# Order of TensorE's last pair in each group, the place of the sums of squares, the gate and the lows, the x loads and the last output tile in a Mamba-2 layer kernel

### Which function is being tuned?

```python
xn = layernorm(x)
proj = xn @ in_proj_w.T                      # z (gate), x, B, C, dt
hs, B, C = silu(conv(x, B, C))
y = intra-chunk(C, B, decay, hs) + inter-chunk(C, carried state) + D * hs
g = y * silu(z)
g = g * rsqrt(mean over the group of g * g + eps) * norm_w
s = g @ out_w.T                              # sum over the 8 groups
out = x + s * silu(ffn(xn))
```

### Which lines change?

- Group end: behind the last pair's second state product PE ran `intra` half 0, the second projection of z, `inter` half 0, and, at the beginning of the next group, `intra` half 1. Now it runs the projection, then `intra` half 0, `intra` half 1, `inter` half 0. In the last group the order is as before.
- The last pair's gate for half 0 moves from POOL to DVE; one low part of the out weights moves from DVE to POOL; POOL's wait for DVE's low parts moves behind the seventh pair's second sum of squares.
- Behind the last group POOL adds the last sum of squares ahead of all `rest` operations (before: behind two tiles' rest), and takes the power (`norm`) behind three tiles' rest, not five.
- The last output tile is made in two halves of 256 columns in two banks, each with its own two DVE operations and its own store.
- Prologue: four x tiles are loaded ahead of `wdt` (before: one), its high and low parts are made later; the fourth base product goes ahead of the transposes `hT`, and each `ffn` product waits for its own half of hwT.

```diff
@@ prologue
-                 + [("base", m, FF_BANKS[m]) for m in range(3)]
+                 + [("base", m, FF_BANKS[m]) for m in range(4)]
                  + [("hT", f, f) for f in range(2)]
-                 + [("base", 3, FF_BANKS[3])]
-            sp.dma_start(xin[:, 0, :], d["x"][0]).then_inc(s_x[0], 16)
-            sp.dma_start(wdt[:, :], d["wdt"]).then_inc(s_wd, 16)
-            for m in range(1, NC):
+            for m in range(NC):
                 sp.dma_start(xin[:, m, :], d["x"][m]).then_inc(s_x[m], 16)
+                if m == 3:
+                    sp.dma_start(wdt[:, :], d["wdt"]).then_inc(s_wd, 16)
...
             def ffn_(m):
+                pe.wait_ge(s_hw, 1 + m // CH)
                 if m == 0:
-                    pe.wait_ge(s_hw, 2)
...
@@ mixer, gpsimd
-        OW_POOL = 5
+        OW_POOL = 6
...
                 if not first:
+                    need(pool, ow_lo_dve, g, NP - OW_POOL, 1)
                     add_sq(g, NP - 1, 0, 1)
                     add_sq(g, NP - 1, 1, 1)
...
                     if p + 1 == NP:
-                        gate(g, p, 0)
-                        need(pool, ow_lo_dve, g, NP - OW_POOL)
+                        low_out(g, OW_OWN + 1)
                     if p:
                         add_sq(g, p - 1, 1)
...
+            need(pool, ow_lo_dve, G, NP - OW_POOL, 1)
             add_sq(G, NP - 1, 0, 1)
+            add_sq(G, NP - 1, 1, 1)
             pool.wait_ge(fin_in[0], 32)
-            for m in range(2):
-                rest(m)
-            add_sq(G, NP - 1, 1, 1)
-            for m in range(2, 5):
+            for m in range(3):
                 rest(m)
             norm(G, 1)
-            for m in range(5, NC):
+            for m in range(3, NC):
                 rest(m)
@@ mixer, tensor
+            def output_halves(g, m):
+
+                need(pe, g_lo, g, m + 2)
+                need(pe, out_added, g, 2)
+                for f in range(2):
+                    cols = slice(f * HID // 2, (f + 1) * HID // 2)
+                    for p in range(NP):
+                        for i, (gt, wt) in enumerate(split_terms(g_high(m)[:, p * P:(p + 1) * P], g_low(p, m),
+                                                                 ow_high(p), ow_low(p))):
+                            mm = pe.matmul(bank(f)[:, cols], gt, wt[:, cols], start=p == 0 and i == 0,
+                                           stop=p == NP - 1 and i == 2)
+                    did(mm, out_made if f else half_made)
...
                 if not first:
-                    intra(g, NP - 1, 1, 1)
                     output(g, 0, 1)
...
-                    if not more:
+                    if last and not more:
                         intra(g, p, 0)
                     if more or not last:
                         project(g, 5 + 2 * p, 1)
+                    if not more and not last:
+                        intra(g, p, 0)
+                        intra(g, p, 1)
                     if not more:
                         inter(g, p, 0)
...
-            for m in range(1, NC):
+            for m in range(1, NC - 1):
                 output(G, m, 1, True)
                 if m == 3:
                     variance(G, 1)
+            output_halves(G - 1, NC - 1)
@@ mixer, vector
                 low_first(g, slice(FRONT if last else 0, NP - 1), 1)
-                if last:
-                    low_out(g, OW_POOL)
                 combine(g, NP - 1, 0)
-                for p in range(OW_POOL + last, NP - 1):
+                gate_last(g, 0)
+                for p in range(OW_POOL, NP - 1):
                     low_out(g, p)
...
+            m = NC - 1
+            dve.wait_ge(fin_rest[0], 2 * NC)
+            dve.wait_ge(fin_st[1][0], 16 * (m // 2))
+            for f in range(2):
+                cols = slice(f * HID // 2, (f + 1) * HID // 2)
+                part = slice(HALF + cols.start, HALF + cols.stop)
+                if f:
+                    need(dve, out_made, G, NC, 1)
+                else:
+                    dve.wait_ge(half_made[0], 1)
+                dve.wait_ge(fin_add[0], m - 1)
+                did(dve.scalar_tensor_tensor(acc[:, part], bank(f)[:, cols], rs[:, m:m + 1],
+                                             g2_end[:, m, cols], ALU.mult, ALU.mult), out_added)
+                need(dve, out_added, G - 1, m + 1 + f)
+                dve.tensor_tensor(th[:, part], acc[:, part], oacc[:, m, cols], ALU.add).then_inc(fin_add[0], 1)
```

More of the change, by code:

```diff
@@ L191, in _ @@
                 pool.memset(iot[:, e:e + 1], float(e)).then_inc(s_const, 1)
-            pool.wait_ge(s_hi, 1)
-            pool.tensor_tensor(wdtl[:, :], wdt[:, :], wdth[:, :], ALU.subtract).then_inc(s_lo, 1)
             for b, hb in enumerate(LN_PARTS):
@@ L200, in _ @@
                     pool.tensor_tensor(shift[:, hb], shift[:, hb], rstd[:, hb], ALU.mult).then_inc(s_rstd, 1)
+            pool.wait_ge(s_hi, 1)
+            pool.tensor_tensor(wdtl[:, :], wdt[:, :], wdth[:, :], ALU.subtract).then_inc(s_lo, 1)
             pool.wait_ge(s_hi, 2)
@@ L315, in hi @@
                 act.copy(dst[:, :], src[:, :]).then_inc(s_hi, 1)
-            hi(0, wdth, wdt, s_wd)
             def scaled(m):
@@ L327, in _ @@
                     scaled(m + 1)
+                if m == 3:
+                    hi(0, wdth, wdt, s_wd)
                 made(act, "x", m)
@@ L620, in mixer @@
         g_hi, g_lo = sem("g_hi", NC + 1), sem("g_lo", NC + 1)
-        front_hi, front_lo = sem("front_hi"), sem("front_lo")
+        front_hi, front_lo, half_made = sem("front_hi"), sem("front_lo"), sem("half_made")
         out_made, out_added = sem("out_made", NC), sem("out_added", NC)
@@ L761, in _ @@
             sp.dma_start(x_end, d["x"].rearrange("m p f -> p m f")).then_inc(fin_in[0], 16)
-            for m in range(NC):
+            for m in range(NC - 1):
                 sp.wait_ge(fin_add[0], m + 1)
                 sp.dma_start(d["out"][m], th[:, sl(m % 2)]).then_inc(fin_st[m % 2][0], 16)
-            for i in range(2):
-                sp.wait_ge(fin_st[i][0], 16 * NC // 2)
+            for f in range(2):
+                cols = slice(f * HID // 2, (f + 1) * HID // 2)
+                sp.wait_ge(fin_add[0], NC + f)
+                sp.dma_start(d["out"][NC - 1][:, cols], th[:, HALF + cols.start:HALF + cols.stop])\
+                    .then_inc(fin_st[1][0], 16)
+            sp.wait_ge(fin_st[0][0], 16 * NC // 2)
+            sp.wait_ge(fin_st[1][0], 16 * NC // 2 + 16)
         @block.gpsimd
@@ L1398, in combine, with gate_last @@
                 did(dve.tensor_tensor(y[:, h, old], bank(7)[:, old], y[:, h, old], ALU.add), y_done)
[L1400 to L1404, removed]
+            def gate_last(g, h, back=0):
+                need(dve, y_done, g, 2 * NP - 1 + h, back)
+                need(dve, z_done, g, 2 * NP - 1 + h, back)
+                need(dve, gated, g, 2 * NP - 2 + h, back)
+                did(dve.tensor_tensor(gT[:, NP - 1, sl(h)], y[:, h, :], zb[:, (NP - 1) % 2, sl(h)], ALU.mult), gated)
             def low_out(g, p):
@@ L1446, in group @@
                     combine(g, NP - 1, 1, 1)
-                    gate_last(g, 1)
+                    gate_last(g, 1, 1)
                     low_g(g, 3, 1)
@@ L1515, in _ @@
             combine(G, NP - 1, 1, 1)
-            gate_last(G, 1)
+            gate_last(G, 1, 1)
             low_g(G, 3, 1, FRONT)
```

### What did one profiled run look like?

How to read it: one execution, slowest core, us unless ns; L and a number is a source line. 1 busy time by engine, 2 the same in 40 slices (tenths; PEclk the granted TensorE clock), 3 DMA queues, 4 the chain that set the end, 5 groups by cost and what they waited for, 6 DMA issues and landing times.

```text
span 1652.9 us, 28825 instructions
## 1 busy us (share of the span) xinstructions
PE 1632.0 (99%) x9912; PEld 1368.3 (83%) x9912; DVE 1357.7 (82%) x2231; ACT 1176.1 (71%) x2464; POOL 1004.3 (61%) x745
## 2 busy tenths in 40 slices
PE   7999999999999999999999999999999999999997
PEld 6788888888888888888888888888888888888886
DVE  7779984899849998499876998589984999849996
ACT  5379963799638994499836897379963899549981
POOL 3058861588516884188823787158861688417887
PEclk9999999999999999999999999999999999999999
DMA  3252321222122221223113222132212222122231
GB/s 128 81 199 81 101 66 50 92 96 91 52 83 90 84 84 40 102 90 97 53 39 122 90 92 70 38 110 96 91 52 79 91 86 84 39 102 78 95 136 52
DMA packets 78401, 140.58 MB, mean 85 GB/s; under 512 B 18096, under 2 KB 20144, under 8 KB 77104
## 3 DMA queue, kind: packets, MB, share of 16 engines
q1 hardware_dynamic: 78256, 138.73, 25.4%
HBM read 132.41 MB, written 6.30 MB: 84 GB/s over the span
## 4 chain that ended last, share of the span: by engine, by line
PE 72%; DVE 7%; ACT 6%; issue 5%; POOL 4%; DMA 0%; ACTq 0%; DVEq 0%; POOLq 0%
PE ps L913 38%; PE ps L942 14%; PE ps L1024 6%; PE ps L1035 5%; PE ps L1013 5%; PE ps L999 3%; ACT lm L1137 2%; DVE acc L1317 2%; POOL sqa L805 1%; ACT lm L1145 1%; DVE gT_r L1421 1%; DVE lm L1384 1%; PE ps L981 1%; POOL gT L796 1%; POOL lm L789 1%
## 5 line engine op out<-in xcount | busy, mean ns | idle before, releaser
L913 PE MATMUL ps<-xnT_hi_r,wh 128*128 128x512 f32 x1128 | 464.1, 411 | 0.3 <-PEq L48 0.3
L913 PE MATMUL ps<-xnT_hi_r,wl 128*128 128x512 f32 x1128 | 441.8, 392 | 0.0
L913 PE MATMUL ps<-xnT_lo_r,wh 128*128 128x512 f32 x1128 | 440.2, 390 | 0.0
L1137 ACT ACTIVATE lm<-cb,sTg 128x128 f32<-128x128 f32 x1024 | 325.7, 392 | 115.4 <-PE ps L942 115.0
L781 POOL TENSOR_TENSOR xdl<-xdt,sTg 128x512 f32<-128x512 f32 x128 | 161.2, 1260 | 279.9 <-issue 210.0
L1317 DVE SCALAR_TENSOR_TENSOR acc<-ps,cpar,acc 128x1023 f32<-128x1023 f32 (+2 forms) x213 | 272.7, 1280 | 26.0 <-ACT acc L1117 21.0
L913 PEld LDWEIGHTS ps<-xnT_hi_r,wl 128*128 128x128 f32 x1128 | 211.7, 188 | 48.1
L775 POOL TENSOR_TENSOR wl<-wraw,wh 128x512 fp32r<-128x512 f32 x140 | 181.4, 1296 | 107.0 <-ACT wh L1110 107.0
L913 PEld LDWEIGHTS ps<-xnT_hi_r,wh 128*128 128x128 f32 x1128 | 212.5, 188 | 38.0 <-issue 1.9
L913 PEld LDWEIGHTS ps<-xnT_lo_r,wh 128*128 128x128 f32 x1128 | 212.9, 189 | 37.2
L805 POOL TENSOR_TENSOR sqa<-sqa,sqb 128x512 f32<-128x512 f32 x112 | 189.3, 1693 | 81.0 <-ACT sqb L1150 65.3
(11 more groups left out here) (215 smaller groups left out, 3061.3 us busy)
## 6 DMA issues: line engine op xcount, KB each, us to landing
cb<-cum_rows SPq DMA_DIRECT2D x128, 512.0 KB, 3.8
wraw<-wt_in SPq DMA_DIRECT2D x144, 256.0 KB, 3.3
ow<-owt_in SPq DMA_DIRECT2D x8, 2048.0 KB, 7.7
xin<-x_in SPq DMA_DIRECT2D x8, 256.0 KB, 4.9
ffn_factor<-ff SPq DMA_DIRECT2D x8, 256.0 KB, 2.0
xnT_lo<-ffn_factor SPq DMA_DIRECT2D x1, 2048.0 KB, 8.8
xnT_hi<-x_in SPq DMA_DIRECT2D x1, 2048.0 KB, 15.3
out<-th SPq DMA_DIRECT2D x8, 256.0 KB, 2.0
```

The costliest lines, as they stand in the source:

```text
L913: mm = pe.matmul(bank(proj_bank(n, h)), wt[:, n % 3, k * P:(k + 1) * P], xt[:, k, sl(h)], start=i == 0, stop=i == 3 * KT - 1)
L1137: i = act.activation(lm[:, 2 * h + a, chunk(c)], cb[:, a, chunk(cc)], ACT.Relu, bias=sT[:, 0, cc, 2 * p + a:2 * p + a + 1], scale=-1.0)
```

### What were the times without the change?

| | |
|---|---|
| median of three, us | 1653.59 |
| the profiled execution's own time, us | 1654.57 |
| its span, us | 1652.9 |
| PE / DVE / ACT / POOL busy, share of the span | 99% / 82% / 71% / 61% |
| granted TensorE clock, mean | 0.999 |
| chain that ended last: PE, DVE, ACT, POOL | 72%, 7%, 6%, 4% |
| first transpose of x on PE starts, us | 8.51 |
| DVE idle before the statistics of x tile 1 (wait for its load), us | 0.83 |
| last product of the last output tile starts on PE, us | 1646.45 |
| store of a 256 KB output tile, from issue to landing, us | 2.0 |

### What was predicted before the run?

PE, 99% busy and in program order, was taken to bound the kernel; group ends 1.4, tail 4.8, second x tile 0.6 and hs wait 0.4 sum to 7.2 us saved, so 1646.4 us, range 1643.8 to 1649.8.

### What happened to the run time?

The kernel needs nearly the same time, 0.16% more.

| | before | changed |
|---|---|---|
| median, us | 1654.05 (22 runs) | 1656.97 (22 runs) |
| ratio to before, 95% interval | | 1.0016 (1.0011 to 1.0022) |
| span of the profiled execution, us | 1652.9 | 1655.5 |
| period of a group (from the second variance to the seventh, over 5), us | 196.74 | 197.23 |
| from the seventh variance to the end of the span, us | 229.4 | 227.7 |

The changed kernel is 0.16% slower: about 2.7 us by the ratio, 2.6 us in the two spans. The time was predicted 7.2 us the other way.

The account below looks back on a forecast made before the run.

Parts of the forecast that it names:

- I take 0.2 us off per end, 1.4 us in all: Seven group ends: joining two intra halves in one PE run (1.97 us, one alone 1.09) saves about 0.2 us each.
- the late y of half 0: Group ends: half 0's y comes about a microsecond later and pushes back the chain to the variance products.
- one POOL sum fewer beside DVE's lows: Group ends: one sum fewer there pulls the variance chain forward, against the later y; no size of its own.
- the prediction's 0.25: Group ends before the change: POOL's last sum is 0.25 us late, from a 0.48 us variance start against 0.23 dense.
- strongest way to the other side: Late y delays lows, gate and last sum over a microsecond per end; rests hold last tile; 1655 us, slower 0.03.
- The tail, predicted at 4.8 us: After the last group: shorter PE waits, earlier power and half-width last operations, less split and rest costs, save 4.8 us.
- PE's wait of 2.3 us for the last sum: Tail: PE's wait for the last sum of squares, behind two tiles' rest on POOL, should go, 2.3 us.
- The 0.6 us wait for the last low: Tail: PE's 0.6 us wait for a low part of the out weights that DVE makes late should go.
- POOL's rests may take 0.5 us back: Tail: POOL's rests must end by about 1644 us and may cost 0.5 us of the gain.
- The split products: Tail: splitting the products into 256 columns costs perhaps 0.3 us.
- The start, predicted at 1.0 us: Prologue: the second x tile comes earlier, 0.6 us, and the fourth base product covers a wait, 0.4 us.
- the wait for hs: Prologue: the fourth base product covers PE's 0.4 us wait for hs, a gain of 0.4 us.

### Why was the prediction wrong?

**Main cause: DVE's low part of the out weights beside a POOL sum.** The change moved POOL's wait for DVE's lows behind the seventh pair's second sum of squares, so this sum now runs while DVE makes the low that stands between half 0's gate and g's lows. It takes 1.78 us there and 0.68 us without a neighbour. From it hang g's lows, half 1's gate, its square, the last sum and PE's variance products. In the kernel before, one such low in a group took 1.78 us too, beside POOL's gate, but g's lows waited for ACT behind it anyway; what is new is that the slow low stands on the chain. A group's period, from one variance to the next, grew from 196.74 to 197.23 us, 3.4 us over seven ends. With only POOL's wait put back the period was 196.68 us and the kernel took 1651.62 us (ratio to before 0.9987) instead of 1656.97 (1.0016). The Trainium skill, "SBUF — State Buffer", section "Who interferes with whom", says that a DVE instruction with two SBUF inputs contends with a GpSimd instruction that reads SBUF, and that the later one blocks. The trace agrees: POOL's sum starts first, at 430.14 us, and ends at 431.88; the low starts at 430.65 and ends at 432.43.

This cause accounts for the sign of the result and not for the whole miss. With the wait put back the kernel was 0.13% faster than before, some 2 us, where 7.2 were forecast. Between the forecast change (7.2 us less) and the measured one (2.7 us more) lie 9.9 us. The group ends make 4.8 of them (1.4 forecast as a gain, 3.4 measured as a loss) and the tail 3.1 (4.8 forecast, 1.7 measured), which leaves 2.0 for the start.

**"I take 0.2 us off per end, 1.4 us in all": the step that failed.** The saving on PE came and was a little larger: towards the second variance the two intra halves of the pair before start 1.35 us later than in the kernel before (408.70 against 407.35) and half 1's inter products only 1.08 (434.17 against 433.09), so 0.27 us is saved. But the variance came 0.78 us later behind them, so each end lost 0.5 us. The prediction named the late y of half 0 as the danger and let "one POOL sum fewer beside DVE's lows" cancel it. It counted the place that the sum left and not the place to which it went. In its old place two sums stood beside the second of g's lows of 1024 columns (2.31 us); with one sum there it still took 2.30 us, so leaving gained nothing, and the new place cost 1.1 us on DVE, 0.56 us of it in the period.

PE's saving is also not what sets the period. PE already waited for the last sum at each end before: the variance started 0.48 us behind the product ahead of it, where 0.32 is seen in the changed kernel's tail with the sum ready, so by that the sum was 0.16 us late (the prediction's 0.25 took the dense pace for the base). With POOL's wait put back PE saved 0.37 us on the same stretch, half 1's inter products starting at 432.83, but the variance came 0.27 us later behind them, and the period was less than 0.1 us shorter than before. Time taken off PE shows there only if the last sum comes earlier too.

**The late y was real.** With the order of intra alone the kernel was 0.38% slower than before and each end lost 0.85 us. Moving the gate to DVE repairs that: the late gate takes 0.77 us on DVE, against 1.68 on POOL. The gate, the moved low and the moved wait alone, with y on time, lost 0.48 us per end; there the gate took 1.63 us beside POOL's low, and the low behind it 1.78 beside the sum. The parts do not add up, because each shifts what runs beside what. The prediction's strongest way to the other side (1655 us) had the two places right, the wait at the variance and POOL's rests under the last tile, but put the delay on y and at over a microsecond an end.

**The tail, predicted at 4.8 us, gave 1.7.** PE's wait of 2.3 us for the last sum went, as said. Two terms were off. The 0.6 us wait for the last low did not go but became 0.8; DVE's gate took 1.86 us there beside POOL, and the low behind it 1.78. With POOL's wait put back this wait was gone. And "POOL's rests may take 0.5 us back" was too small: with all rests behind the last sum POOL sat idle for 4.0 us, its last rest ended at 1651.46 us, where the prediction asked for about 1644, and DVE's last tile waited for it while PE had begun its last product at 1648.78. With one tile's rest ahead of the sum the stretch from the seventh variance to the end was 1.8 us shorter. The split products started 0.12 us apart for 256 columns where 512 take 0.23, so 48 of them take about 0.1 us more than 24 whole ones, not 0.3.

**The start, predicted at 1.0 us, gave nothing that these runs show.** Two steps were missed. In the kernel before, ACT's table load of 1.28 us ran in idle time at 0.80, ahead of the copy of wdt; with the copy moved, the load stands behind the wait for the first shift (6.70 to 7.98), and the first transpose starts at 8.95, not 8.51. And POOL's low of wdt now runs beside DVE's scaling of x, which takes 1.24 us instead of 0.54. Warming the table alone brought the first transpose to 7.68 and not the dt products (18.07 against 18.04). With wdt's parts made early and the loads in their new order these started at 16.43, and the kernel was 2 us faster than the changed one (ratios to before 1.0003 and 1.0016, whose intervals just touch). The Trainium skill, "ScalarE: Activation LUTs", section "What happens when an `exp` ACTIVATE runs", says that the load is placed right before the ACTIVATE that needs it; the trace agrees as to the order, with the load's end at 7.98 and the first ACTIVATE's start at 7.99. The fourth base product did cover the wait for hs (0.4 us), but PE then waited 0.8 us for DVE's convolution of C, which ends 0.14 us before the transposes of cum in the kernel before (59.01 and 59.15) and 0.15 in the changed one (59.87 and 60.02): DVE sets the pace there.

How much the start lost is open: kernels with one and the same prologue start the transposes of cum between 58.3 and 59.2 us (before) and between 58.3 and 60.0 us (changed) in their profiles.

### What carries over to other kernels?

When an operation moves, cost both places: what it leaves, and what runs beside it where it goes. A POOL operation with SBUF inputs beside a DVE operation of two SBUF inputs on the chain cost 1.1 us of DVE's time here and 0.56 us of each period, twice what PE saved, and nothing in either engine's busy share showed it; the durations of one form, compared by place, do. A slow operation off the chain costs nothing until a change puts it on the chain. A wait that looks idle, like POOL's for DVE's lows, can be what keeps two engines apart.

And look where ACT's first table load falls when the first ACT instruction changes. With a copy first it ran in idle time at 0.80 us; with the scaling of x first it ran at 6.70 and delayed the first transpose.

### What did the runs show of the hardware that was not expected?

- DVE's tensor_scalar with one SBUF tensor input was slowed by POOL too: 1.48 and 1.24 us beside a POOL subtraction, 0.53 to 0.55 alone.
- DVE's operations with one of two inputs in PSUM were not: the last sum of y's half 1 took 0.69 us before at 415.09, beside POOL (415.20 to 416.50), and 0.69 at 436.02 with POOL idle.
- ACT's table load ran ahead of one wait and behind two. With the copy of wdt first, which has one wait, it ran at 0.80 us although the copy got its data only at 4.22 (before) and 7.18 (wdt's parts early); with the scaling of x first, which has two, it ran at 6.70. Later in the kernel before, a load for an ACTIVATE with one wait ran at 26.69, before DVE made that input (26.78 to 27.49), and a load for one with two waits at 29.80, after DVE had finished. No experiment changed the number of waits alone.
- The first dt products start 0.4 us apart instead of 0.23 for up to 1.7 us (four steps from 18.61 to 20.26 in the changed kernel, none in the kernel with wdt's parts early), while the granted clock from 16 to 22 us is shown as 1.00. As an estimate, at one column in a cycle 512 columns take 0.43 us at 1.2 GHz and 0.21 at 2.4 GHz; that the clock was the lower one in these steps is not shown. The same prologue shows none or several such steps from one profile to the next, so they can be a part of the spread at the start.
